# Attention and feed-forward kernel: norms in two rounds per group, scores from f16 parts of the unit vectors

## What was changed

The inverse norms of a group are made in two rounds: the first, behind the second `ss` job (slot 2), serves pairs 0, 1, 6 and 7; the second, behind the fourth (slot 5), serves pairs 2 to 5. Each round has half the rows, so 64 elements a partition in place of 128, and the 8 VectorE instructions and the transfers run twice a group. The unit vectors of the next group's pair 0 move from place 4 to place 0 of slot 7. The float32 tile of unit vectors becomes single; right behind each multiplication VectorE makes its f16 high part (a copy) and its f16 low part (a subtraction), in two buffers each, and the scores are three f16 matmuls (high by high, high by low, low by high) summed in PSUM in place of one float32 matmul.

```diff
-    (3, 5): ["apply"],
+    (3, 5): ["norms0", "apply"],
...
-    (6, 3): ["norms"],
+    (6, 3): ["norms1"],
...
-UNITS_AT = (0, 0, 0, 0, 0, 0, 0, 4)
+UNITS_AT = (0, 0, 0, 0, 0, 0, 0, 0)
...
-NORM_ROWS = 2 * QKT
+NORM_ROWS = QKT
...
+def sum_place(i, group):
+
+    turn = (SS_FIRST if group == 0 else SS_ORDER).index(i)
+    return 2 * group + turn // 2, turn % 2
...
-        units = [sb(f"units{b}", [P, 2, TOK]) for b in range(2)]
+        units = sb("units", [P, 2, TOK])
+        units_hi = [sb(f"units_hi{b}", [P, 2, TOK], f16) for b in range(2)]
+        units_lo = [sb(f"units_lo{b}", [P, 2, TOK], f16) for b in range(2)]
...
-            def load_norms(g, j, parity):
-
-                r = norm_round(g, j)
-                if j == 0 or isinstance(g, int) and g == 0 and j == EARLY_PAIRS:
-                    sp.wait_ge(norms_out, r * 16 + 16)
-                if j and not (isinstance(g, int) and g == 0 and j < 2):
+            def load_norms(g, j):
+
+                r, place = sum_place(j // 2, g)
+                sp.wait_ge(norms_out, r * 16 + 16)
+                if g or j >= 2:
...
-                load_norms(g, 4, 1 - b)
-                load_norms(g, 5, 1 - b)
-                load_norms(g, 6, 1 - b)
+                load_norms(g, 4)
+                load_norms(g, 5)
+                if prep:
+                    pack_sums(2 * g + 2, job_of(g, "ss", SS_ORDER[1], prep, fin))
+                load_norms(g, 6)
+                if prep:
+                    norms_to_dram(2 * g + 2)
                 dens_to_dram(g, b, 0)
                 load_dens(g, b, 0)
                 load_dens(g, b, 1)
-                load_norms(g, 7, 1 - b)
+                load_norms(g, 7)
                 if prep:
-                    pack_sums(g + 2, b, job_of(g, "ss", SS_ORDER[-1], prep, fin))
-                    norms_to_dram(g + 2, b)
-                    load_norms(g + 1, 0, b)
-                    load_norms(g + 1, 1, b)
+                    load_norms(g + 1, 0)
+                    pack_sums(2 * g + 3, job_of(g, "ss", SS_ORDER[3], prep, fin))
+                    load_norms(g + 1, 1)
+                    norms_to_dram(2 * g + 3)
...
             def scores(g, j, s, kt):
                 if s == 0 and kt == 0:
 
-                    pe.wait_ge(units_ready, g * PAIRS + (j + 1))
+                    pe.wait_ge(units_low, g * PAIRS + (j + 1))
...
-                for e in range(2):
-                    own = slice(e * DH, (e + 1) * DH)
-                    c = (e * KT + kt) * SEQ
-                    keys = units[j % 2][own, 1, s * SEQ + kt * P:s * SEQ + (kt + 1) * P]
-                    mm = nc.tensor.matmul(score[:, s, c:c + SEQ], keys, units[j % 2][own, 0, s * SEQ:(s + 1) * SEQ],
-                                          start=True, stop=True)
+                hi, lo = units_hi[j % 2], units_lo[j % 2]
+                for n, (keys, queries) in enumerate(((hi, hi), (hi, lo), (lo, hi))):
+                    for e in range(2):
+                        own = slice(e * DH, (e + 1) * DH)
+                        c = (e * KT + kt) * SEQ
+                        mm = nc.tensor.matmul(score[:, s, c:c + SEQ],
+                                              keys[own, 1, s * SEQ + kt * P:s * SEQ + (kt + 1) * P],
+                                              queries[own, 0, s * SEQ:(s + 1) * SEQ], start=(n == 0), stop=(n == 2))
...
+                if g or j:
+
+                    dve.wait_ge(units_low, g * PAIRS + j)
+                t = raw_place(2 * j, parity)
+                nc.vector.tensor_tensor(units[:, :, :], raw[:, t:t + 2, :], norms[j % 2][:, :, :], ALU.mult)\
+                    .then_inc(units_ready, 1)
+
+            def unit_parts(g, j):
+
+                dve.wait_ge(units_ready, g * PAIRS + (j + 1))
+                if g or j >= 2:
 
                     dve.wait_ge(scores_full, g * (2 * PAIRS) + 2 * (j - 1))
-                t = raw_place(2 * j, parity)
-                nc.vector.tensor_tensor(units[j % 2][:, :, :], raw[:, t:t + 2, :], norms[j % 2][:, :, :], ALU.mult)\
-                    .then_inc(units_ready, 1)
+                nc.vector.tensor_copy(units_hi[j % 2][:, :, :], units[:, :, :]).then_inc(units_high, 1)
+                dve.wait_ge(units_high, g * PAIRS + (j + 1))
+                nc.vector.tensor_tensor(units_lo[j % 2][:, :, :], units[:, :, :], units_hi[j % 2][:, :, :],
+                                        ALU.subtract).then_inc(units_low, 1)
...
                             if j + 1 < PAIRS:
                                 unit_vectors(g, j + 1, b)
+                                unit_parts(g, j + 1)
                             elif prep:
                                 unit_vectors(g + 1, 0, 1 - b)
+                                unit_parts(g + 1, 0)
...
-                                inverse_norms(g + 2)
+                                inverse_norms(2 * g + 2 + step)
```

More of the change, by code:

```diff
@@ L119 @@
 assert SS_FIRST[-1] == SS_ORDER[-1] == 2 and SS_FIRST[0] == SS_ORDER[0] == 0
-EARLY_PAIRS = 4
 class Job:
@@ L161, with norm_row @@
 RAW_SINGLE = 12
-NORM_ROWS = 2 * QKT
+NORM_ROWS = QKT
 PACKED = NORM_ROWS * TOK // P
-SUM_SEL, DEN_SEL = 32 + 6, 32 + 7
+SUM_SEL, DEN_SEL = 32 + 2, 32 + 7
 def raw_place(t, parity):
     return t if t < RAW_SINGLE else t + 4 * parity
[L172 to L179, removed]
+def sum_place(i, group):
+    turn = (SS_FIRST if group == 0 else SS_ORDER).index(i)
+    return 2 * group + turn // 2, turn % 2
+def norm_row(t, place, e):
+    return NORM_ROWS // 4 * (t % 4) + 2 * place + e
 def build(nc, x, wq, wkv, wo, w1, w2, vectors, sel32, out):
@@ L200, in build @@
         ident = consts[:, 0:P]
-        sum_sel = [consts[:, P + 6 - 2 * i:P + 38 - 2 * i] for i in range(4)]
+        sum_sel = [consts[:, P + 2 - 2 * i:P + 34 - 2 * i] for i in range(2)]
         den_sel = [consts[:, P + SUM_SEL + 7 - j:P + SUM_SEL + 39 - j] for j in range(PAIRS)]
@@ L254, in build @@
         sum_rows = nc.dram_tensor("sum_rows", (2, NORM_ROWS, TOK), f32, kind="Internal").ap()
-        norm_rows = nc.dram_tensor("norm_rows", (2, NORM_ROWS, TOK), f32, kind="Internal").ap()
+        norm_rows = nc.dram_tensor("norm_rows", (4, NORM_ROWS, TOK), f32, kind="Internal").ap()
         den_rows = nc.dram_tensor("den_rows", (2, 2, PAIRS, 2, SEQ), f32, kind="Internal").ap()
@@ L285, in build @@
         units_ready = sem("units_ready")
+        units_high = sem("units_high")
+        units_low = sem("units_low")
         scores_full = sem("scores_full")
@@ L341, in load_residual, with pack_sums @@
                 sp.dma_start(residual[:, :, :].rearrange("p (s t) d -> p s t d", s=2), x_g[g]).then_inc(res_loaded, 16)
-            def pack_sums(r, parity, last_ss):
+            def pack_sums(r, last_ss):
                 taken(sp, last_ss)
@@ L347, in pack_sums, with norms_to_dram @@
                 for c in range(4):
-                    sp.dma_start(sum_rows[parity, c * rows:(c + 1) * rows, :], sumsq[32 * c:32 * c + rows, :])\
+                    sp.dma_start(sum_rows[r % 2, c * rows:(c + 1) * rows, :], sumsq[32 * c:32 * c + rows, :])\
                         .then_inc(sums_out, 16)
                 sp.wait_ge(sums_out, r * 64 + 64)
-                sp.dma_start(packed[:, :], sum_rows[parity].rearrange("r (b q) -> (r b) q", q=PACKED))\
+                sp.dma_start(packed[:, :], sum_rows[r % 2].rearrange("r (b q) -> (r b) q", q=PACKED))\
                     .then_inc(sums_packed, 16)
-            def norms_to_dram(r, parity):
+            def norms_to_dram(r):
                 sp.wait_ge(rnorm_steps, r * NEWTON_STEPS + NEWTON_STEPS)
-                sp.dma_start(norm_rows[parity].rearrange("r (b q) -> (r b) q", q=PACKED), rnorm[:, :])\
+                sp.dma_start(norm_rows[r % 4].rearrange("r (b q) -> (r b) q", q=PACKED), rnorm[:, :])\
                     .then_inc(norms_out, 16)
-            def load_norms(g, j, parity):
-                r = norm_round(g, j)
-                if j == 0 or isinstance(g, int) and g == 0 and j == EARLY_PAIRS:
-                    sp.wait_ge(norms_out, r * 16 + 16)
-                if j and not (isinstance(g, int) and g == 0 and j < 2):
+            def load_norms(g, j):
+                r, place = sum_place(j // 2, g)
+                sp.wait_ge(norms_out, r * 16 + 16)
+                if g or j >= 2:
                     sp.wait_ge(units_ready, g * PAIRS + (j if j == PAIRS - 1 else j - 1))
                 for e in range(2):
-                    row = norm_row(2 * j, e)
-                    rows = norm_rows[0 if isinstance(r, int) and r == 0 else parity, row:row + NORM_ROWS // 4 + 1:NORM_ROWS // 4, :]
+                    row = norm_row(2 * j, place, e)
+                    rows = norm_rows[r % 4, row:row + NORM_ROWS // 4 + 1:NORM_ROWS // 4, :]
                     sp.dma_start(norms[j % 2][e * DH:(e + 1) * DH, :, :], rows.partition_broadcast(DH))\
@@ L398, in first @@
                 load_x(1)
[L399 to L403, removed]
+                pack_sums(0, first_job("ss", SS_FIRST[1]))
```

(27 more changed lines are left out.)

## The computation

```python
x = layernorm(tokens)
x = rmsnorm(x) * norm_w
q, k, v = x @ Wq, *split(x @ Wkv)              # 16 heads of 64
q = q / max(|q|, 1e-12) * (q_gamma + 1) * 8    # |.| over the 64 of a head
k = k / max(|k|, 1e-12) * (k_gamma + 1) * 8
sim = tanh(q @ k.T / 50) * 50 / 8
x1 = tokens + (softmax(sim) @ v) @ Wo
bw1, bw2 = alpha * sign(w)                     # alpha: mean |w| of a row
out = x1 + gelu(layernorm(x1) @ bw1.T + b1) @ bw2.T + b2
```

## Where the time went without the edit

| | before |
|---|---|
| median of 3 runs | 1263.54 us (1258.88 to 1264.08) |
| profiled execution: its own time / its span | 1265.63 us / 1263.8 us |
| mean granted TensorE clock | 0.972 of full speed |
| TensorE matmul (PE) busy | 1166.2 us (92%) |
| TensorE weight load (PEld) busy | 572.4 us (45%) |
| VectorE (DVE) busy | 670.0 us (53%) |
| ScalarE (ACT) busy | 919.0 us (73%) |
| GpSimd (POOL) busy | 440.6 us (35%) |
| chain of waits, by engine | PE 61%, DMA 17%, DVE 13%, SyncE's queue 5% |

### Its profile

One profiled execution on the slowest core, in us unless ns is written; L12 is line 12 of the kernel. 1 busy time (PEld: TensorE's weight loads), 2 busy tenths in 40 slices (PEclk: granted clock), 3 DMA queues, 4 the chain that ended last, 5 costly groups with the idle time before them and its releaser, 6 DMA issues.

```text
span 1263.8 us, 20527 instructions
## 1 busy us (share of the span) xinstructions
PE 1166.2 (92%) x7560; PEld 572.4 (45%) x7560; DVE 670.0 (53%) x952; ACT 919.0 (73%) x1251; POOL 440.6 (35%) x551
## 2 busy tenths in 40 slices
PE   5796999999999998989999998999999999999775
PEld 1343444444444544444445444444544444454432
DVE  3455465654646464564755546474554647545532
ACT  6695788687777867768786876878687788767440
POOL 0243343324334332524324243432424343233410
PEclk9997999999999998999999999999999999999887
DMA  3424335251433524245262334526243452524330
GB/s 107 101 71 104 84 86 149 55 144 55 129 85 91 143 55 124 56 102 132 57 160 68 100 83 99 134 56 160 63 105 84 99 135 58 151 68 104 91 81 8
DMA packets 81984, 121.18 MB, mean 96 GB/s; under 512 B 8768, under 2 KB 39872, under 8 KB 81888
## 3 DMA queue, kind: packets, MB, share of 16 engines
q1 hardware_dynamic: 81072, 119.09, 37.1%
q10 hardware_dynamic: 816, 0.80, 0.2%
HBM read 112.90 MB, written 6.95 MB: 95 GB/s over the span
## 4 chain that ended last, share of the span: by engine, by line
PE 61%; DMA 17%; DVE 13%; SPq 5%; issue 2%; ACT 1%; POOL 0%; DVEq 0%; ACTq 0%; POOLq 0%
PE score L714 14%; PE work L671 12%; PE work L651 12%; DMA norms<-norm_rows 12%; PE work L632 8%; PE work L656 5%; PE den_ps L730 4%; PE work L662 3%; DVE units L893 3%; DMA norm_rows<-rnorm 2%; SPq L392 2%; DVE rden L876 2%; DVE o_sb L901 2%; DMA den_rows<-rden 2%; DVE rnorm L844 1%
## 5 line engine op out<-in xcount | busy, mean ns | idle before, releaser
L496 POOL TENSOR_TENSOR key_sums<-probs 128x512 f32<-128x512 f32 x256 | 358.5, 1422 | 604.6 <-ACT probs L599 603.4
L594 ACT ACTIVATE probs<-score 128x1024 f32<-128x1024 f32 x256 | 259.6, 1029 | 136.6 <-PE score L714 136.6
L714 PE MATMUL score<-units 64*128 64x256 f32 x2048 | 270.6, 406 | 32.4 <-DVE units L893 32.2
L599 ACT ACTIVATE probs<-probs 128x1024 f32<-128x1024 f32 x256 | 258.6, 1073 | 0.2
L542 ACT ACTIVATE squares<-work 128x512 f32<-128x512 f32 x256 | 155.1, 606 | 139.8 <-PE work L651 137.4
L671 PE MATMUL work<-probs,v_sb 128*64 128x256 f32 x2048 | 249.5, 386 | 0.5 <-ACT raw L563 0.5
L714 PEld LDWEIGHTS score<-units 64*128 64x128 f32 x2048 | 196.5, 195 | 110.4 <-issue 52.6
L893 DVE TENSOR_TENSOR units<-raw,norms 128x1024 f32<-128x1024 f32 x128 | 176.5, 1379 | 73.3 <-DMA norms<-norm_rows 72.6
L671 PEld LDWEIGHTS work<-probs,v_sb 128*64 128x64 f32 x2048 | 135.8, 137 | 115.5 <-issue 59.1
L927 DVE COPY o_sb<-work 128x512 f32<-128x512 f32 x128 | 88.2, 689 | 172.3 <-PE work L671 172.1
L632 PE MATMUL work<-o_sb,wo_sb 128*128 128x512 f32 x240 | 106.0, 594 | 0.0
(11 more groups left out here) (87 smaller groups left out, 1072.1 us busy)
## 6 DMA issues: line engine op xcount, KB each, us to landing
norms<-norm_rows SPq DMA_DIRECT2D x256, 256.0 KB, 5.1
dens<-den_rows SPq DMA_DIRECT2D x128, 256.0 KB, 4.6
x_in<-in_tokens_dram SPq DMA_DIRECT2D x16, 256.0 KB, 3.7
residual<-in_tokens_dram SPq DMA_DIRECT2D x16, 256.0 KB, 3.0
out_dram<-out_sb SPq DMA_DIRECT2D x16, 256.0 KB, 2.2
den_rows<-rden SPq DMA_DIRECT2D x128, 4.0 KB
sum_rows<-sumsq SPq DMA_DIRECT2D x68, 16.0 KB
packed<-sum_rows SPq DMA_DIRECT2D x17, 64.0 KB, 1.8
```

The source lines that it names most:

```text
L496: nc.gpsimd.tensor_tensor(key_sums[b][:, s, :, :], tiles[:, :, 0, :], tiles[:, :, 1, :], ALU.add)\
L594: nc.scalar.activation(probs[j % 2][s][:, :], score[:, s, :], ACT.Tanh, scale=1.0 / SOFTCLAMP).then_inc(scores_taken, 1)
L599: nc.scalar.activation(probs[j % 2][s][:, :], probs[j % 2][s][:, :], ACT.Exp, scale=SOFTCLAMP * DH ** -0.5).then_inc(probs_ready, 1)
L714: mm = nc.tensor.matmul(score[:, s, c:c + SEQ], keys, units[j % 2][own, 0, s * SEQ:(s + 1) * SEQ], start=True, stop=True)
```

## Forecast, written ahead of the run

TensorE, its matmuls busy 92% of the span, was taken to bound the kernel where the change acts. From 1263.5 us, minus 57 (scores), minus 25 (turns), plus 29 (VectorE) gave 1210 us, between 1165 and 1255.

## On the chip

Slower: a run takes 0.69% more time than it did.

The changed kernel takes 1270.43 us (median of 12 runs, 1261.51 to 1276.46) against 1261.78 us for the kernel before in the same runs: 0.7% slower (ratio 1.0069, 95% interval 1.0049 to 1.0090). The forecast was 1210 us.

What follows compares the result with a forecast made beforehand.

Steps and rivals of the forecast that it cites:

- TensorE's work: Pair's scores on TensorE: 1.93 us to 1.5 as 24 f16 matmuls, 0.45 us saved on each of 128 pairs, 57 us.
- The turn of a group: Scores waiting for unit vectors whose norms come late, 1.6 us a turn: the early round removes 15 x 1.6 = 25 us.
- What VectorE's new work costs: VectorE gets some 340 us more, about 1010 in all; most falls into idle time, 0.23 us a pair charged, 29 us.
- the 48 us for small norm instructions: On VectorE, some 3 us a group of small norm instructions, counted in the some 340 us of added work.
- strongest way to a slower kernel: VectorE delays bank copies and feed-forward chain; 120 us reach TensorE against 82 gained, about 1300 us; slower at all: chance 0.13.

## Review

### Why the prediction was wrong

**TensorE's work: right, a little more than said.** A pair's scores were to go from 1.93 to about 1.5 us. They went to 1.42. The two row halves overlap, as assumed: two of the 24 f16 matmuls start together every 0.11 us, and one after the other they would take 2.6 us. TensorE was busy 65.2 us less, against 57 forecast.

**The turn of a group: right in its mechanism, too small.** The early norm round was to remove 25 us of waits for unit vectors. With the rounds alone the kernel took 1227.0 us against 1260.0 for the kernel before: the waits fell by 25.4 us, and the same matmuls took 13 us less, with a mean granted clock of 0.985 instead of 0.972. All of TensorE's matmuls were the same; what differed was that it no longer stood still at the turn. In the changed kernel itself, with the parts, these waits fell by 19 us in place of 25, and the clock stayed at 0.972.

**What VectorE's new work costs: the step that failed.** The prediction took some 340 us of new VectorE work against the mean load over the span (above 80%), let most of it fall into idle time, and charged 29 us, 0.23 a pair. VectorE's busy time in fact rose less (276 us, to 75%): the 48 us for small norm instructions was too much, as with half the rows they took 6.5 us more in all. But TensorE's idle time rose by 67 us net of 19 us saved on waits of scores for unit vectors, so the new waits are about 87 us, 0.68 a pair, three times the charge. This is the main cause of the outcome: TensorE's 65 us saved, and the turn's, were given back as waits for VectorE, whose cast and subtraction stand in the queue on which TensorE's PSUM banks depend. Without the subtraction alone (the f16 matmuls kept, all on the high parts) the kernel took 1223.9 us in place of 1270.4. Without the parts and with float32 scores it took 1227.0. The prediction had named this path as its strongest way to a slower kernel, with two fifths of some 300 us for the parts reaching TensorE and about 1300 us; the size was 87 of 287 us, three tenths. So the mechanism was seen, and the step that failed was to take the mean load as the measure of how much of it would show.

**Why the idle time did not take it up.** There are two reasons, and both could have been read from the trace of the kernel before.

First, the idle time lay elsewhere. In the changed kernel VectorE was busy 31.0 of 32 us from the end of slot 3 to slot 7. In the kernel before it had been busy 22.2 there, so 9.8 us were idle, and four pairs' parts at the 2.3 us estimated for one take 9.2. Its long rest, 96 us in all, is the wait for the output projection in slot 3. Moving the same cast and subtraction behind the PSUM copies did not help: the kernel took 1330.2 us, as TensorE now waited for the low parts (38.9 us in the 600 us from 400 to 1000) more than it had for the copies.

Second, part of VectorE's idle time was not free. It was the wait for a transfer at the head of its queue, with the copy of `pv` (the product of probabilities and values) out of PSUM behind it: reciprocal, a transfer to DRAM and one back, multiplication, unit vectors, and then the copy. Such a chain has to be shorter than TensorE's work in the same stretch; in one group of the changed kernel it took 17.8 us from the reciprocals to TensorE's next job, and TensorE waited 1.76 us at its end. The change made the chain longer by the cast and the subtraction, 1.9 us a pair when undisturbed, and TensorE's side shorter by 0.51 us a pair. With pair 7's norms loaded ahead of the reciprocals' transfers, and two multiplications by reciprocals put behind the copy of `pv`, the kernel with all the work of the change took 1237.1 us, 33 us less; TensorE's waits for copies of `pv` fell from 25.4 to 2.9 us in these 600.

**What alone gave nothing back.** VectorE and GpSimd slow each other down: with GpSimd's sums over 16 of 256 queries the cast took 694 ns instead of 869 and VectorE was busy 88 us less. TensorE's wait for the second layer norm's apply (`residual`), 11.9 us in 600, went. But the kernel still took 1268.9 us: VectorE waited 36 us longer for norms at the head of its queue, and TensorE's wait for the copy of `pv` behind those of pair 7 rose from 12.0 to 24.8 us in 600. What the lighter VectorE gained in slot 5 was lost in slot 6, behind a transfer that came no earlier. The Trainium skill ("SBUF — State Buffer", Who interferes with whom) says that a cast in a two-port mode and a GpSimd instruction hold the shared port pair in turn, each for a whole instruction. The trace agrees in that a cast took 0.69 us alone and 1.64 beside a GpSimd sum; it doesn't show the turns.

**The second norm round.** By itself it cost nothing that shows, as the rounds alone took 33 us less than the kernel before. Beside the parts it isn't free. In the changed kernel the small instructions of the early round, the unit vectors and the parts stand in one unbroken row in front of the residual add (`x`), and TensorE's waits for that add were 12.9 us in 600. Without the subtraction they were 2.8, and with the parts and one late round there were none.

**What stays open.** With the two waits for transfers cut, 24.8 us in 600 remain as waits for `x` and `residual`. Those for `residual` went with the shorter GpSimd sums as well as without the subtraction, those for `x` without the subtraction or without the early round; no run tried any of this together with the cut transfers, nor a place for the parts in slot 3's rest. That the higher clock with the rounds alone comes from the missing pauses fits the traces (the last section), but was not tested by itself.

### What to carry to other kernels

When work moves from the busiest engine to one with idle time, ask of each stretch, not of the mean, what that engine's idle time is: time in which nothing is due, or a wait at the head of an in-order queue that later work shares. Write down the chain from one hand-over to the next on both engines; a saving on one side and a cost on the other both eat the same slack. The Trainium skill ("Perfetto Trace Analysis", Optimization Strategy) says that a kernel can have several regimes in which the most-contended engine differs; the trace agrees: over the span TensorE was busy 87% and VectorE 75%, in the 32 us that held most of the new waits TensorE 87% and VectorE 97%.

### What the runs showed of the hardware

A group of 24 f16 matmuls of 64 rows and 256 columns, in alternating row halves, took 1.42 us, 0.06 us each, about half the 0.11 us that one of them would take at the pace of the 512-column ones. In the changed kernel a cast of 128x1024 float32 to f16 took 0.69 us (at 603 us), where the subtraction of the same size took 1.22; beside a GpSimd sum (at 611 us) they took 1.64 and 2.18 us.

TensorE's clock fell after pauses. In the kernel before it waited 2.47 us at one turn of a group; the two levels of its clock are 1.2 and 2.4 GHz, and from 560 to 567 us the mean granted clock was 0.82 of full speed (the number after POOL's, busy us of each engine ahead of it):

```profile
560.00:567.00 7.00, 4.11 (x26) 3.23 (x24) 4.57 (x6) 1.01 (x1) 1.34 (x2) 0.82 0.65 162
```

The scores of that pair took 3.53 us, where an undisturbed pair's took 2.00:

```profile
564.13 3.53 PE L714 MATMUL score<-units 64*128 64x256 f32 x16 [2.47 <-DVE units L893]
```

At the next turn the wait was 1.01 us, and the clock stayed at 1.00 from 634 to 645 us. Of the eight turns from 400 to 1000 us, the four with waits of 1.63 to 2.47 us were followed by scores that took 3.53 to 3.79 us a pair, the four with waits of 1.01 to 1.16 us by scores that took 2.00. The same 8584 matmul instructions were busy 1101.0 us in the changed kernel at a mean granted clock of 0.972, and 1126.3 and 1139.6 us at 0.944 (the parts with one late norm round) and 0.943 (the parts behind the copies), where the scores waited longest for low parts.
